# An audio tower's attention: sums of values in two quadrants, ranking scores in turns, and layer 0's ticks dealt by columns

## The chip, the cores and the metric

One core of a Trainium2 chip runs the kernel. The metric is the device time of one execution in microseconds (us); the time of the kernel before is the median of three runs.

## What is computed

The reference is a small audio tower of two layers over 4 sequences of 746 tokens with 128 channels. A convolution over five frames makes the tokens. Layer 0 is causal attention with 8 heads (two keys in three are kept beside the first four), then a product-key memory; layer 1 is attention over the 16 best keys of each query, then a gated expert layer.

```python
h = tok(x)                                   # 5-frame patches @ W, relu, batch norm
n = layernorm(h); q, k = rope(n @ Wq + bq), rope(n @ Wk + bk); v = n @ Wv + bv
h = h + softmax(mask(q @ k.T / 4)) @ v @ Wo + bo          # 8 heads of 16; causal, kept keys
n = layernorm(h); s = (n @ Wq.T + bq) . keys               # 8 heads, 2 halves, 128 sub keys
idx = top8(top8(s[0])[:, None] + top8(s[1])[None])         # 8 rows of 16384 for each head
h = h + sum(gelu(n . w_down[idx]) * softmax(best) * w_up[idx])
n = layernorm(h); x = n + depthwise_conv3(n); q, k, v = split(x @ w_qkv + b)
h = h + softmax(top16(q @ k.T / sqrt(128))) @ v @ w_o + b_o
n = layernorm(h); p = top2(softmax(n @ Wg)) normalised
h = h + sum over i of sum over experts of gelu((n * p_i) @ W1[e] + b1[e]) @ W2[e] + b2
```

## The kernel before

**Tiling.** A sequence of 750 (padded) tokens is six tiles of 125 rows, 24 tiles in all. An item is one head of one tile: 8 items a tile, 144 of layer 0 for the first three sequences (items 0 to 143), 48 more "late" ones for the fourth, 192 of layer 1. Keys stand in chunks of 125; of the kept keys the six tiles of a sequence see 1, 2, 3, 3, 4 and 4 chunks (`chunks0`), and in layer 1 all six.

**A head's way.** TensorE makes the scores (`scores0`, L484), VectorE adds the mask and takes the maximum (L1283), ScalarE takes the exponent (L920), TensorE transposes chunk by chunk (L519), ScalarE copies the transposes out (L958), TensorE sums the values: for each chunk one product of 17 columns (16 of the head and one of ones, for the divisor) with 125 rows' probabilities (L535). Such a product with 32-bit numbers is two records in the trace, a transpose one. `row = QUAD * (h % 4)` puts a head's sums into one quarter of 32 partitions of bank O, all chunks into the same. At the tile's end ScalarE copies bank O (`finish_copy`, L967), TensorE turns it (L545), VectorE divides (L1341, L1342), TensorE turns back (L552), ScalarE copies (L973), TensorE multiplies by the output weights (L561, L562) and VectorE adds (L1350). The first head of the next tile may not write bank O before that copy (`o_free`, L530).

**Order of the work.** Everything is written out by hand: each engine runs the same list of steps k from -10 to 200, with 8 steps for each tile of the product-key memory. In step k the tile g = (k + 10) // 8 is ranked: turned (L649), multiplied by the query weights (L657), scored against sub keys in two halves of four heads (`rank_scores`, L669), its best eight found on VectorE. Its 64 gathers of 125 rows are issued by POOL (L1820), in four rings of 16; VectorE takes the products (L1535), ScalarE scales rows (L1070), TensorE sums them (L690), which frees the ring. Layer 0's attention runs beside it as ticks: `tick0(n)` transposes item n - 1, sums the values of item n - 2 and makes the scores of item n + 1, and does what `at0` and `projecting0` hang on that tick (a tile's end, the projections L606 of the next sequence through bank F). `ticks0(k)` says which ticks stand in step k. Up to k = -2 that is fixed; the ticks 24 to 157 are dealt to the 56 steps -1 to 54 by their number, two or three each. From k = 57 on each step holds one head of layer 1 (`tick1`), and from k = 59 the late items go beside them. After step 200 the last 48 heads of layer 1 run without the memory, then the experts (L859, L874).

**Norms.** A tile of layer 0 must be normed ahead of its ranking. `NORMED` says after which tiles' ends this is done and for which tiles; each time takes a square root on ScalarE, with a load of its table (L904), and the exponent's table is loaded again after it.

Of the kernel before, what the change touches and what calls it, by code (L numbers as in the profile page):

```python
# [62 lines left out]
def audio_tower(nc, t):  # L63

    with ExitStack() as ctx:
# [13 lines left out]
        q_slot = [sb(f"q_slot{s}", [C, H * ROWS]) for s in range(Q_SLOTS)]  # L79
        o_sb = sb("o_sb", [C, 2, ROWS])  # L80
        qk_late = sb("qk_late", [C, T_PAD + KEYS0_PAD])
        v_late = sb("v_late", [ROWS, H, 4, VW])
        o_late = sb("o_late", [C, 2, ROWS])
        o_tok = sb("o_tok", [ROWS, C])
# [4 lines left out]
        ones_row = sb("ones_row", [1, ROWS])  # L89
        tokw = sb("tokw", [CONTEXT * D_IN, C])  # L90
        cols = sb("cols", [C, 64])
# [53 lines left out]

        O_W = 2 * ROWS
        LATE = 1
# [168 lines left out]

        NORMED = {0: (0, 1), 1: (1, 2), 2: (2, 3), 5: (3, 6), 11: (6, 12), 17: (12, 18)}

# [136 lines left out]
        def _(pe):  # L455
# [66 lines left out]
            def values(layer, n, closing):  # L522

                h, b = n % H, n // H // TPB
                v_n = values0(b) if layer == 0 else v_b[:, b % 2, :, :, :]
                if closing:
                    pe.wait_ge(pt_ready, 1)
                    pe.sem_inc(pt_ready, -1)
                if h == 0:
                    pe.wait_ge(o_free, 1)  # L530
                    pe.sem_inc(o_free, -1)  # L531
                last = n_chunks(layer, n) - 1
                row, column = QUAD * (h % 4), ROWS * (h // 4)
                for c in range(last + 1):
                    ins = pe.matmul(bank[BANK_O][row:row + VW, column:column + ROWS], v_n[:, h, c, :],  # L535
                                    pt[n % 2][:, ROWS * c:ROWS * (c + 1)], start=(c == 0), stop=(c == last))
                if h == H - 1:
                    ins.then_inc(o_ready, 1)

            def finish_turn(bk, late=0):  # L540
                pe.wait_ge(osb_ready[late], 1)
                pe.sem_inc(osb_ready[late], -1)
                take(bk)
                for f in range(2):
                    ins = pe.transpose(bank[bk][0:ROWS, C * f:C * (f + 1)], (o_sb, o_late)[late][:, f, :], ident[:, :])  # L545
                ins.then_inc(o_turned[late], 1)
# [35 lines left out]
            def late_values(k):  # L582
                for n in late_item(k, "values"):
                    h, last = n % H, chunks0[n // H] - 1
                    row = QUAD * (h % 4)
                    pe.wait_ge(late_pt_ready, 1)
                    pe.sem_inc(late_pt_ready, -1)
                    for c in range(last + 1):
                        ins = pe.matmul(bank[LATE][row:row + VW, 0:ROWS], v_late[:, h, c, :],
                                        late_pt[:, ROWS * c:ROWS * (c + 1)], start=(c == 0), stop=(c == last))  # L590
                    ins.then_inc(late_o, 1)

            def late_finish(k):
                for _ in late_tile(k, "turn"):
                    finish_turn(BANK_X, 1)
# [106 lines left out]
            for j in range(2 * B):  # L702
                b, f = divmod(j, 2)
                pe.matmul(bank[j][:, 0:HALF], tokw[:, :], patches[:, b, HALF * f:HALF * (f + 1)],
                          start=True, stop=True).then_inc(y_here, 1)
# [17 lines left out]
            def tick0(n):  # L723
# [4 lines left out]
                if n + 1 < ITEMS0:  # L728
                    scores0(n + 1)
                for _ in at0(n, "turn"):  # L730
                    finish_turn(BANK_F)
                for _ in at0(n, "back"):
# [13 lines left out]
            for n in range(SOLO):  # L746
                tick0(n)
            finish_turn(BANK_F)
            finish_back(BANK_F)
# [23 lines left out]
            def tick1_end(n, bk):  # L773
                for _ in at1(n, "turn"):
                    finish_turn(bk)
                for _ in at1(n, "back"):
# [62 lines left out]
            def last_piece(at):  # L839
                if at == LAST["turn"]:  # L840
                    finish_turn(BANK_SUM)
                if at == LAST["back"]:
# [49 lines left out]
        def _(act):  # L892
# [90 lines left out]
            def late_rest(k):  # L983
# [6 lines left out]
                for n in late_item(k, "copy"):  # L990
                    h = n % H
                    row = QUAD * (h % 4)
                    act.wait_ge(late_o, 1)
                    act.sem_inc(late_o, -1)
                    ins = act.copy(o_late[row:row + VW, h // 4, :], bank[LATE][row:row + VW, 0:ROWS])
                    if h == H - 1:
# [118 lines left out]
            def tick0(n, ranked=None):  # L1115
                if n < ITEMS0:
                    exp0(n)
                for _ in at0(n, "copy"):
                    finish_copy()
                for _ in at0(n, "move"):  # L1120
# [16 lines left out]
            for n in range(SOLO):  # L1137
                tick0(n)
            finish_copy()
            finish_back(BANK_F)  # L1140
# [14 lines left out]
            def between_items(n, fin, second):  # L1155
                for _ in at1(n, "copy"):
                    finish_copy()
                for _ in at1(n, "move"):
# [43 lines left out]
            for n in range(D_ITEMS, ITEMS1 + 2):  # L1202
# [9 lines left out]
                if n + 1 < ITEMS1:  # L1212
                    copy_scores(n + 1)
            finish_copy()

# [25 lines left out]
        def _(dve):  # L1241
# [359 lines left out]
            dve.memset(v_late[:, :, :, :], 1.0)  # L1601
            dve.memset(o_late[:, :, :], 0.0)
            for k in range(3):
# [33 lines left out]


            norm_stats(0, TPB)
            dve.wait_ge(rest_copied, 6)  # L1640
# [257 lines left out]
```

## Time and profile before

| | us |
|---|---|
| median of three runs | 2923.05 |
| lowest and highest run | 2911.89, 2926.96 |
| the profiled execution | 2915.02 |
| its span, first to last instruction | 2912.3 |
| busy in it: TensorE, VectorE, ScalarE, POOL | 2259.9, 2115.2, 1580.4, 1820.4 |
| granted TensorE clock, mean | 0.884 |

Busy shares are means over stages with different limits, so the table says only that no engine is full throughout. What a stage is worth is read from its own stretch of the trace: which engine is busy there, and which wait ends last. In the rows, PE is TensorE, PEld its weight loads, DVE VectorE, ACT ScalarE, POOL GpSimd; a name with q is the engine's sequencer, which waits for a semaphore on the line named.

### The profile page before, as it was taken

What the parts mean: (1) busy time and instruction counts of PE and PEld (TensorE: products, weight loads), DVE (VectorE), ACT (ScalarE), POOL (GpSimd) and SP (SyncE); (2) the same over time, 40 slices, a digit from 0 to 9 for tenths busy, and PEclk for the clock granted to TensorE, in tenths of its full rate; (3) what the DMA queues carried; (4) which work ended last, traced back from release to release, by engine and by line L of the source; (5) the groups of instructions that cost most, each with busy time, mean ns of one, the idle gap of its engine ahead of it and who ended that gap; (6) DMA issues with size and microseconds to landing.
All of it is one profiled execution on the core that took longest, in us unless ns stands there. A gap on an engine that the chain in (4) does not pass through costs nothing. (4 is left out here: it accounts for less than half of the span.)

```text
span 2912.3 us, 45932 instructions
## 1 busy us (share of the span) xinstructions
PE 2259.9 (78%) x11680; PEld 1537.7 (53%) x11680; DVE 2115.2 (73%) x8379; ACT 1580.4 (54%) x3469; POOL 1820.4 (63%) x1780
## 2 busy tenths in 40 slices
PE   4678778868677777777787777777776787889998
PEld 2445445545455555555565555555554555644444
DVE  3353655544678888888889888888976688867776
ACT  2344534554445566555566655555555466756665
POOL 0164756664777777777777777777774023356776
PEclk7788888788778998989999998989887899999999
DMA  3032323332333333333333333333332100000000
GB/s 69 27 94 63 106 77 95 97 97 67 104 105 104 104 103 104 102 97 104 101 102 103 104 104 92 102 100 104 104 102 66 60 3 2 2 1 4 7 4 7
DMA packets 91896, 217.87 MB, mean 75 GB/s; under 512 B 37664, under 2 KB 40891, under 8 KB 91397
## 3 DMA queue, kind: packets, MB, share of 16 engines
q0 software_dynamic: 73728, 201.42, 24.0%
q1 hardware_dynamic: 17503, 13.49, 1.9%
q8 instruction: 99, 1.62, 0.2%
q14 instruction: 144, 1.18, 0.1%
q10 hardware_dynamic: 422, 0.16, 0.0%
HBM read 210.35 MB, written 1.53 MB: 73 GB/s over the span
## 5 line engine op out<-in xcount | busy, mean ns | idle before, releaser
L1820 POOL DMA_INDIRECT arena<-in_tables,idx x1536 | 1503.3, 979 | 724.1 <-issue 455.4
L535 PE MATMUL psum<-att,v_b 125*17 125x125 f32 x3120 | 453.6, 298 | 34.1 <-PEq L531 34.1
L1070 ACT ACTIVATE arena<-arena,vals 125x128 f32<-125x128 f32 x1536 | 462.4, 389 | 15.6 <-ACTq L1066 10.7
L535 PEld LDWEIGHTS psum<-att,v_b 125*17 125x17 f32 x3120 | 302.9, 106 | 157.6 <-issue 96.2
L690 PE MATMUL psum<-arena,ident 125*125 125x128 f32 (+1 forms) x2624 | 371.3, 300 | 7.8 <-PEq L687 7.7
L1535 DVE CUSTOM_DVE_ANT_0 arena<-arena,xn 125x128 f32<-125x128 f32 x1536 | 340.6, 286 | 48.7 <-DMA arena<-in_tables,idx 45.3
L690 PEld LDWEIGHTS psum<-arena,ident 125*125 125x125 f32 x2624 | 335.8, 192 | 44.9 <-issue 29.6
L519 PEld LDWEIGHTS psum<-ident,att 125*125 125x125 f32 x1560 | 250.0, 217 | 168.2 <-issue 160.5
L938 ACT ACTIVATE att<-att,negmax 125x746 f32<-125x746 f32 x144 | 131.7, 914 | 361.0 <-ACTq L937 354.4
L495 PE MATMUL psum<-QK,q_slot 128*125 128x512 f32 x384 | 240.4, 712 | 95.7 <-PEq L494 95.5
L1836 POOL TENSOR_TENSOR att<-att 128x500 f32<-128x500 f32 x192 | 238.3, 1245 | 109.6 <-POOLq L1835 108.7
L519 PE MATMUL psum<-ident,att 125*125 125x125 f32 x1560 | 267.2, 306 | 47.4 <-PEq L513 47.1
L1795 DVE TENSOR_TENSOR att<-psum,arena 128x1000 f32<-128x1000 f32 x192 | 229.0, 1198 | 100.0 <-DVEq L1794 99.1
L1235 ACT ACTIVATE att<-att,cols 128x1000 f32<-128x1000 f32 x192 | 215.9, 1129 | 115.2 <-ACTq L1234 115.0
L1283 DVE CUSTOM_DVE_ANT_0 att<-psum,stage 125x375 f32<-125x375 f32 (+3 forms) x144 | 75.6, 526 | 268.4 <-DVEq L1280 267.8
L501 PE MATMUL psum<-QK,q_slot 128*125 128x234 f32 x384 | 135.1, 437 | 163.8 <-PEq L500 162.8
L1830 POOL TENSOR_TENSOR att<-att,stage 125x746 f32<-125x746 f32 x48 | 78.6, 1637 | 249.9 <-POOLq L1828 249.9
L874 PE MATMUL psum<-att,arena 128*128 128x500 f32 x384 | 194.1, 587 | 11.7 <-PEq L873 11.7
L920 ACT ACTIVATE att<-att,negmax 125x375 f32<-125x375 f32 (+3 forms) x144 | 84.6, 588 | 211.9 <-ACTq L919 211.7
L933 ACT COPY att<-psum 125x512 f32<-125x512 f32 (+1 forms) x288 | 134.9, 468 | 109.2 <-ACTq L932 106.7
L859 PE MATMUL psum<-xT,arena 128*128 128x500 f32 x384 | 192.5, 584 | 0.0
L501 PEld LDWEIGHTS psum<-QK,q_slot 128*125 128x125 f32 x384 | 67.8, 209 | 219.9 <-issue 219.7
(196 smaller groups left out, 3626.5 us busy)
## 6 DMA issues: line engine op xcount, KB each, us to landing
arena<-in_tables,idx POOLq DMA_INDIRECT x1536
q_slot<-QK SPq DMA_DIRECT2D x336, 7.8 KB
arena<-in_W SPq DMA_DIRECT2D x2, 2048.0 KB, 10.2
arena<-in_x SPq DMA_DIRECT2D x5, 186.5 KB
stage<-in_mask SPq DMA_DIRECT2D x1, 793.5 KB
q_slot<-qk_late SPq DMA_DIRECT2D x48, 7.8 KB
pkwq<-in_pkwq SPq DMA_DIRECT2D x1, 512.0 KB, 13.6
pkkeys<-in_pkkeys SPq DMA_DIRECT2D x1, 512.0 KB, 13.9
```

The lines of the kernel that those rows point to most:

```text
L495: pe.matmul(bank[s1_banks(n)][0:ROWS, :], lhsT, KT[:, 0:512], start=True, stop=True).then_inc(s_ready, 1)
L501: pe.matmul(bank[s1_banks(n) + alone(n)][0:ROWS, 0:T_REAL - 512], lhsT, KT[:, 512:T_REAL], start=True, stop=True).then_inc(s_ready, 1)
L519: ins = pe.transpose(dst, pr[n % 3][:, ROWS * c:ROWS * (c + 1)], ident[0:ROWS, 0:ROWS])
L535: ins = pe.matmul(bank[BANK_O][row:row + VW, column:column + ROWS], v_n[:, h, c, :], pt[n % 2][:, ROWS * c:ROWS * (c + 1)], start=(c == 0) ...
L690: ins = pe.matmul(sum_bank[:, 0:C * w], ident[0:ROWS, 0:ROWS], G[0:ROWS, c, r:r + w, C:2 * C] if w > 1 else G[0:ROWS, c, r, C:2 * C], star ...
L874: pe.matmul(y_bank[g % 2][:, 0:GROUP], w2[:, m, :], g_sum[m % FF_RING], start=(m == 0), stop=(m == FCH - 1)).then_inc(chunk_done, 1)
L1070: ins = act.activation(up, up, ACT.Copy, scale=vals[:, k:k + 1])
L1235: act.activation(zg[m % FF_RING], zg[m % FF_RING], ACT.Gelu, bias=col("b1", m)).then_inc(g_ready, 1)
L1535: ins = dve.tensor_tensor_reduce(down, down, xn2[:, g % 3, :], 1.0, 0.0, ALU.mult, ALU.add, xdot[:, k:k + 1])
L1795: dve.tensor_tensor(zg[m % FF_RING], bank[m % FF_RING][:, 0:GROUP].unsqueeze(1).to_broadcast([C, 2, GROUP]), gate[:, :, g * GROUP:(g + 1) ...
L1820: pool.indirect_dma_start(out=G[:, c, r, :], out_offset=None, in_=t["tables"], in_offset=bass.IndirectOffsetOnAxis(ap=idx[p][:, k:k + 1], ...
L1836: pool.tensor_tensor(g_sum[m % FF_RING], zg[m % FF_RING][:, 0, :], zg[m % FF_RING][:, 1, :], ALU.add).then_inc(gs_ready, 1)
```

## The change

- **Values.** Even chunks of a head go into one quadrant of bank O, odd chunks into the next one: a head has two quadrants, two heads fill 128 partitions, and a tile's sums take four groups of 125 columns instead of two. The late items do the same in their bank.
- **A tile's end.** The copy reads 500 columns. The two transposes become four products with a 128 x 64 matrix, which turn and add even and odd at once: `fold`, the sum of two halves of the identity, or `even_only` for a tile of one chunk, whose odd quadrants hold nothing. Layer 0, layer 1 and the late items get their place for it: `o_sb0`, `o_sb1`.
- **Ranking scores.** The loop takes the two halves of the array's rows (c = 0 and 1) in turns instead of four and four, and takes both banks first.
- **Ticks.** `ticks0` deals the same 134 ticks to the same 56 steps by the columns that TensorE streams (`columns0`), 159,860 in all, instead of by number. Tile 3 is normed by itself, tiles 4 and 5 together after it.

```diff
-        O_W = 2 * ROWS
+        O_W = 4 * ROWS
+        fold = tokw[:, 0:2 * QUAD]
+        even_only = ident[:, :].rearrange("p (h t d) -> p h t d", h=2, t=2)[:, :, 0, :]
+        odd_only = ident[:, :].rearrange("p (h t d) -> p h t d", h=2, t=2)[:, :, 1, :]
+        o_sb1 = S(3900, O_W).rearrange("p (f n) -> p f n", f=4)
+        o_late = o_sb0[:, :, :]
-        NORMED = {0: (0, 1), 1: (1, 2), 2: (2, 3), 5: (3, 6), 11: (6, 12), 17: (12, 18)}
+        NORMED = {0: (0, 1), 1: (1, 2), 2: (2, 3), 3: (3, 4), 5: (4, 6), 11: (6, 12), 17: (12, 18)}
+        def columns0(n):
+            def chunks(i):
+                return chunks0[i // H % TPB] if 0 <= i < ITEMS0 else 0
+            def turned(c):
+                return ROWS * c
+            def summed(c):
+                return ROWS * ((c + 1) // 2)
+            at_finish = sum(2 * C for stage in ("turn", "back", "out") for _ in at0(n, stage))
+            at_project = sum(TPB * ROWS // 2 for f in range(2) for _ in projecting0(n, 3 + f))
+            at_project += sum(T_PAD // 2 for part in PARTS for _ in projecting0(n, part))
+            at_project += sum(8 * C for _ in projecting0(n, PROJECT0_VALUES))
+            return ROWS + ROWS * chunks(n + 1) + turned(chunks(n - 1)) + summed(chunks(n - 2)) + at_finish + at_project
+        def columns0_until(n):
+            return sum(columns0(i) for i in range(TICKS_TILE1.stop, n))
         def ticks0(k):
...
-            j, n, total = k - C_STEPS.start, len(C_STEPS), TICKS0 + 1 - TICKS_TILE1.stop
-            return range(TICKS_TILE1.stop + total * j // n, TICKS_TILE1.stop + total * (j + 1) // n) if j < n else range(0)
+            j, n, total = k - C_STEPS.start, len(C_STEPS), columns0_until(TICKS0 + 1)
+            return range(*(next(i for i in range(TICKS_TILE1.stop, TICKS0 + 2) if columns0_until(i) * n >= total * part)
+                           for part in (j, j + 1))) if j < n else range(0)
             def values(layer, n, closing):
...
-                row, column = QUAD * (h % 4), ROWS * (h // 4)
+                column = ROWS * (h // 2)
                 for c in range(last + 1):
+                    row = QUAD * (2 * (h % 2) + c % 2)
                     ins = pe.matmul(bank[BANK_O][row:row + VW, column:column + ROWS], v_n[:, h, c, :],
-                                    pt[n % 2][:, ROWS * c:ROWS * (c + 1)], start=(c == 0), stop=(c == last))
+                                    pt[n % 2][:, ROWS * c:ROWS * (c + 1)], start=(c < 2), stop=(c >= last - 1))
-            def finish_turn(bk, late=0):
+            def finish_turn(o, one_chunk, bk, late=0):
                 pe.wait_ge(osb_ready[late], 1)
                 pe.sem_inc(osb_ready[late], -1)
                 take(bk)
-                for f in range(2):
-                    ins = pe.transpose(bank[bk][0:ROWS, C * f:C * (f + 1)], (o_sb, o_late)[late][:, f, :], ident[:, :])
+                for f in range(4):
+                    ins = pe.matmul(bank[bk][0:ROWS, 2 * QUAD * f:2 * QUAD * (f + 1)], o[:, f, :],
+                                    even_only if one_chunk else fold, start=True, stop=True)
             def rank_scores(half):
...
-                for c, bk in ((0, BANK_Y), (1, BANK_X)):
-                    take(bk)
-                    for hh in range(4):
+                take(BANK_Y)
+                take(BANK_X)
+                for hh in range(4):
+                    for c, bk in ((0, BANK_Y), (1, BANK_X)):
-            def finish_copy():
+            def finish_copy(o):
...
-                both(act.copy(o_sb[:, :, :], bank[BANK_O][:, 0:O_W].rearrange("p (f n) -> p f n", f=2)),
+                both(act.copy(o, bank[BANK_O][:, 0:O_W].rearrange("p (f n) -> p f n", f=4)),
                      o_free, osb_ready[0])
+            settle(dve.tensor_tensor(fold.rearrange("p (h d) -> p h d", h=2), even_only, odd_only, ALU.add))
```

The late items' `late_values` and their copy (49 partitions of two quadrants instead of 17) follow the same pattern.

**Where the ticks move.** By the change's own count, steps before held between 250 columns (step 53) and 5,131 (steps 4, 24 and 44), and steps 49 to 54 together 4,649; after, most hold between 2,500 and 3,400, with one to five ticks, and step 54 holds the last 13 ticks with 2,643 columns. The two places that follow show it on TensorE at the end of layer 0 and on ScalarE at tile 3's norm.

TensorE at the end of layer 0's ticks, before: the last heads' transposes (L519) and values (L535), tile 17's end (L545, L552, L561, L562), the memory's sums (L690), and the turn (L466) and projection (L627) of the first sequence for layer 1.

```order
L519 MATMUL psum<-ident,att 125x125 x4
L535 MATMUL psum<-att,v_b 17x125 x8
L657 MATMUL psum<-x2T,pkwq 128x125 x4
L545 MATMUL psum<-ident,o_sb 125x128 x2
L690 MATMUL psum<-arena,ident 125x256 x8
L669 MATMUL psum<-pkkeys,qhT 125x128 x8
L690 MATMUL psum<-arena,ident 125x256 x8
L552 MATMUL psum<-ident,o_tok 128x125
L561 MATMUL psum<-a0w,oT 125x128
L562 MATMUL psum<-rows,ones_row 125x128
L466 MATMUL psum<-ident,stage 128x125 x6
L627 MATMUL psum<-stage,a1w 128x375 x2
```

The same place after the change (transposes are L546 there, values L564, the turn of sums L574, back L582, out L591 and L592, the memory's sums L722, the projection L657).

```order
L546 MATMUL psum<-ident,att 125x125 x4
L564 MATMUL psum<-att,v_b 17x125 x4
L657 MATMUL psum<-stage,a1w 128x375 x2
L564 MATMUL psum<-att,v_b 17x125 x4
L722 MATMUL psum<-arena,ident 125x256 x8
L574 MATMUL psum<-tokw,o_sb 125x64 x4
L582 MATMUL psum<-ident,o_tok 128x125
L591 MATMUL psum<-a0w,oT 125x128
L592 MATMUL psum<-rows,ones_row 125x128
L657 MATMUL psum<-stage,a1w 128x375 x2
```

The last heads' values stood ahead of two of the memory's sums and of the sequence's turn; now they stand around its first projection, and tile 17's end follows in one step, with one block of the memory's sums (8 products of 256 columns) ahead of it and none within it.

ScalarE behind the end of tile 3, after the change: the exponents (L952), the copies of transposes (L990), the wider copy of sums (L999), and the root (L936) with the two table loads. Before, there is no root between tile 2's and that for tiles 3 to 5.

```order
L999 COPY o_sb<-psum 128x500
L990 COPY att<-psum 125x500
L1094 ACTIVATE gl<-gl 125x32
L952 ACTIVATE att<-att,negmax 125x500
L936 ACT_TABLE_LOAD
L936 ACTIVATE std<-std 125x1
L990 COPY att<-psum 125x500
L1103 ACTIVATE arena<-arena,vals 125x128 x3
L952 ACT_TABLE_LOAD
L952 ACTIVATE att<-att,negmax 125x500
```

One root, one table for it and one load of the exponent's table came in; the root that is left for tiles 4 and 5 takes two columns instead of three.

## Rows read from the trace of the kernel before

**Rows 1.** Stages: length; busy PE, PEld, DVE, ACT, POOL (instructions); granted clock; DMA share, GB/s.
```profile
148.00:800.00 652.00, 496.19 (x2315) 340.30 (x2314) 342.64 (x1994) 298.87 (x809) 411.89 (x430) 0.83 0.31 89
800.00:1300.00 500.00, 368.50 (x2221) 271.31 (x2220) 420.81 (x1879) 279.13 (x725) 382.41 (x386) 0.88 0.36 103
1300.00:2080.00 780.00, 603.00 (x3851) 451.08 (x3850) 681.01 (x3032) 456.33 (x1141) 580.68 (x590) 0.91 0.35 101
...
2312.00:2550.00 238.00, 197.94 (x1171) 143.67 (x1170) 196.15 (x382) 162.07 (x218) 75.06 (x46) 0.94 0.04 17
2560.00:2907.00 347.00, 334.33 (x841) 153.52 (x840) 246.18 (x241) 225.38 (x207) 238.30 (x192) 1.00 0.02 4
```

**Rows 2.** Waits, 148 to 800 us; columns: total, times, longest.
```profile
DVE att L1283 <- DVEq L1280: 226.3, 87, 12.5
ACT att L920 <- ACTq L919: 174.7, 84, 6.4
POOL arena L1820 <- issue: 128.6, 414, 1.5
ACT att L958 <- ACTq L955: 118.5, 82, 6.7
POOL arena L1820 <- POOLq L1817: 111.2, 14, 23.3
...
PE psum L606 <- PEq L458: 49.4, 18, 6.4
...
PE psum L535 <- PEq L531: 28.3, 14, 3.2
...
PE psum L627 <- PEq L458: 13.5, 1, 13.5
```

**Rows 3.** Busy time by stretches of steps: 10 to 13, 42 to 45, 49 to 54.
```profile
280.90:315.80 34.90, 24.41 (x108) 16.75 (x107) 23.62 (x154) 17.05 (x60) 20.66 (x22) 0.77 0.27 78
652.30:714.10 61.80, 51.61 (x214) 33.83 (x213) 30.67 (x161) 22.21 (x59) 30.47 (x32) 0.79 0.24 69
746.60:800.60 54.00, 28.69 (x131) 21.20 (x130) 38.90 (x231) 29.22 (x87) 41.20 (x43) 0.72 0.36 104
```

**Rows 4.** Groups by line and form, 148 to 800 us; columns: busy, mean ns, idle.
```profile
L535 PE MATMUL psum<-att,v_b 125*17 125x125 f32 x732 | 118.1, 306 | 28.3 <-PEq L531 28.3
...
L904 ACT ACT_TABLE_LOAD x8 | 10.3, 1283 | 7.8 <-ACTq L903 7.7
...
L545 PE MATMUL psum<-ident,o_sb 128*125 128x128 f32 x32 | 7.9, 338 | 2.3 <-PEq L458 2.3
...
L967 ACT COPY o_sb<-psum 128x250 f32<-128x250 f32 x16 | 5.6, 347 | 0.0
...
L910 ACT COPY xT<-psum 128x500 f32<-128x500 f32 x3 | 1.7, 576 | 2.6 <-ACTq L909 2.6
```

**Rows 5.** Timeline of PE, 563.2 to 564.2 us; columns: start, length, what.
```profile
563.21 0.38 PE L519 MATMUL psum<-ident,att 125*125 125x125 f32 x2
563.52 0.60 PE L535 MATMUL psum<-att,v_b 125*17 125x125 f32 x4
```

**Rows 6.** Timeline of PE's weight loads, the same microsecond.
```profile
563.52 0.33 PEld L535 LDWEIGHTS psum<-att,v_b 125*17 125x17 f32 x4
```

**Rows 7.** Timeline of PE, one half of the ranking scores.
```profile
566.15 1.68 PE L669 MATMUL psum<-pkkeys,qhT 64*125 64x128 f32 x16
```

**Rows 8.** Timeline of PE, the router's logits (eight columns each).
```profile
2437.91 1.48 PE L785 MATMUL psum<-wg,xT 128*125 128x8 f32 x12
```

**Rows 9.** Waits of POOL, 800 to 2230 us.
```profile
POOL arena L1820 <- POOLq L1817: 28.9, 38, 5.8
```

**Rows 10.** Waits of DVE, 1300 to 2080 us.
```profile
DVE m L1298 <- DVEq L1289: 22.3, 42, 2.8
...
DVE h_tok L1567 <- DVEq L1564: 10.3, 8, 1.9
```

**Rows 11.** Waits of DVE, 2312 to 2560 us.
```profile
DVE m L1329 <- DVEq L1289: 20.5, 21, 3.9
```

More of the change, by code:

```diff
@@ L79, in audio_tower @@
         q_slot = [sb(f"q_slot{s}", [C, H * ROWS]) for s in range(Q_SLOTS)]
[L80 removed]
+        o_sb0 = sb("o_sb0", [C, 4, ROWS])
         qk_late = sb("qk_late", [C, T_PAD + KEYS0_PAD])
         v_late = sb("v_late", [ROWS, H, 4, VW])
[L83 removed]
         o_tok = sb("o_tok", [ROWS, C])
@@ L89, in audio_tower @@
         ones_row = sb("ones_row", [1, ROWS])
-        tokw = sb("tokw", [CONTEXT * D_IN, C])
+        tokw = sb("tokw", [C, C])
         cols = sb("cols", [C, 64])
@@ L584, in late_values @@
                     h, last = n % H, chunks0[n // H] - 1
-                    row = QUAD * (h % 4)
                     pe.wait_ge(late_pt_ready, 1)
@@ L588, in late_values @@
                     for c in range(last + 1):
+                        row = QUAD * (2 * (h % 2) + c % 2)
                         ins = pe.matmul(bank[LATE][row:row + VW, 0:ROWS], v_late[:, h, c, :],
-                                        late_pt[:, ROWS * c:ROWS * (c + 1)], start=(c == 0), stop=(c == last))
+                                        late_pt[:, ROWS * c:ROWS * (c + 1)], start=(c < 2), stop=(c >= last - 1))
                     ins.then_inc(late_o, 1)
             def late_finish(k):
-                for _ in late_tile(k, "turn"):
-                    finish_turn(BANK_X, 1)
+                for tile in late_tile(k, "turn"):
+                    finish_turn(o_late, chunks0[tile % TPB] == 1, BANK_X, 1)
                 for _ in late_tile(k, "back"):
@@ L703, in _ @@
                 b, f = divmod(j, 2)
-                pe.matmul(bank[j][:, 0:HALF], tokw[:, :], patches[:, b, HALF * f:HALF * (f + 1)],
+                pe.matmul(bank[j][:, 0:HALF], tokw[0:CONTEXT * D_IN, :], patches[:, b, HALF * f:HALF * (f + 1)],
                           start=True, stop=True).then_inc(y_here, 1)
@@ L729, in tick0 @@
                     scores0(n + 1)
-                for _ in at0(n, "turn"):
-                    finish_turn(BANK_F)
+                for tile in at0(n, "turn"):
+                    finish_turn(o_sb0[:, :, :], chunks0[tile % TPB] == 1, BANK_F)
                 for _ in at0(n, "back"):
@@ L747, in _ @@
                 tick0(n)
-            finish_turn(BANK_F)
+            finish_turn(o_sb0[:, :, :], True, BANK_F)
             finish_back(BANK_F)
@@ L774, in tick1_end @@
                 for _ in at1(n, "turn"):
-                    finish_turn(bk)
+                    finish_turn(o_sb1, False, bk)
                 for _ in at1(n, "back"):
@@ L840, in last_piece @@
                 if at == LAST["turn"]:
-                    finish_turn(BANK_SUM)
+                    finish_turn(o_sb1, False, BANK_SUM)
                 if at == LAST["back"]:
@@ L991, in late_rest @@
                     h = n % H
-                    row = QUAD * (h % 4)
+                    begin = 2 * QUAD * (h % 2)
+                    end = begin + (VW if chunks0[n // H] == 1 else QUAD + VW)
                     act.wait_ge(late_o, 1)
                     act.sem_inc(late_o, -1)
-                    ins = act.copy(o_late[row:row + VW, h // 4, :], bank[LATE][row:row + VW, 0:ROWS])
+                    ins = act.copy(o_late[begin:end, h // 2, :], bank[LATE][begin:end, 0:ROWS])
                     if h == H - 1:
@@ L1118, in tick0 @@
                 for _ in at0(n, "copy"):
-                    finish_copy()
+                    finish_copy(o_sb0[:, :, :])
                 for _ in at0(n, "move"):
@@ L1138, in _ @@
                 tick0(n)
-            finish_copy()
+            finish_copy(o_sb0[:, :, :])
             finish_back(BANK_F)
@@ L1156, in between_items @@
                 for _ in at1(n, "copy"):
-                    finish_copy()
+                    finish_copy(o_sb1)
                 for _ in at1(n, "move"):
@@ L1213, in _ @@
                     copy_scores(n + 1)
-            finish_copy()
+            finish_copy(o_sb1)
             def last_piece(at):
@@ L1601, in _ @@
             dve.memset(v_late[:, :, :, :], 1.0)
-            dve.memset(o_late[:, :, :], 0.0)
             for k in range(3):
```

## The prediction, made before the changed kernel ran

> **What bounds the kernel now.** I read the windows by stage first [rows 1]. The stretch from 148 to 800 us is layer 0's attention beside the first product-key tiles: no engine is full there, TensorE is busiest with 496 of 652 us at a granted clock of 0.83. From 800 to 2230 the gathers run nearly without a break and VectorE is the fuller engine (681 of 780 us in the part shown). From 2312 to 2550 the last 48 heads run alone, VectorE and TensorE both over 80%. From 2560 TensorE is full (334 of 347) with work that the change hardly touches.
>
> Then the waits. POOL issues 64 gathers for each of 24 token tiles; in the first stretch one takes 411.9/430 = 0.96 us and 128.6/414 = 0.31 us of issue behind it [rows 1, 2], so a tile needs 81 us, and nothing can make that stream shorter. But POOL also waits 111.2 us in that stretch for rings and indices, against 28.9 us in all of 800 to 2230 [rows 2, 9]. Work that ends late there pushes the whole gather stream, and all behind it, to the right. So the gain is bounded by 111 us there, 29 us later, and what the heads that run alone give.
>
> What makes POOL wait is the pace of the steps. VectorE waits 226.3 us for scores from TensorE, ScalarE 174.7 us for VectorE's masked scores and 118.5 us for TensorE's transposes [rows 2]: the chain of a head goes round through TensorE, which itself waits 156 us, 49.4 of it for bank F between projections and 28.3 for the free bank of the values' sums. TensorE paces the stretch, not alone.
>
> **The change part by part, in the stretch from 148 to 800.** *Values.* There are 732 records at L535 for 366 products of a chunk, 118.1 us busy [rows 4]. At full clock two records more cost 0.22 us (two transposes 0.38 us, four records 0.60) [rows 5], 0.11 each, a record itself lasts 0.27 (0.38 - 0.11), and a head's last one trails by 0.16. With 122 heads' tails (19.5 us) off, a record costs (118.1 - 19.5)/732 = 0.135 us at this stretch's clock. Heads of 1, 2, 3, 3, 4, 4 chunks become 1, 1, 2, 2, 2, 2 pairs, if the two quadrants of a pair run at once: 154 of the 366 products vanish behind a partner, 308 records, -41.5 us. No row shows two column quadrants at work. The nearest is the ranking scores, where the two halves of the array's rows meet: 16 records took 1.68 us [rows 7], and one behind the other they would take 15 x 0.11 + 0.27 = 1.92. So two parts of the array do run at once where the queue reaches that far. Bounds: 0, and -41.5; I take the full value, since the row that is nearest shows overlap.
>
> The weight loads stand in the way of nothing: four loads at L535, all on the same 125 rows, lie within 0.33 us while their matmuls go on to 0.60 [rows 5, 6]. The Trainium skill (TensorE: Matmul & The Clock Gate, Part 3) says that a load overlaps with matmuls in flight only where the row groups differ; these rows do not agree with it. By that rule the two quadrants, which share all rows, would follow each other, and the sum would be the one of the second rival.
>
> *Ranking scores.* In pairs, 16 records take 7 x 0.11 + 0.27 = 1.04 us, 0.6 less; 14 halves in this stretch (224 records): -8 us. Both banks are now taken first; ScalarE frees BANK_X with the signal that is waited for anyway, and BANK_Y came free a half earlier, so this wait costs nothing; if BANK_Y were late, four matmuls would lose their head start, 0.4 us a half.
>
> *Turn at a tile's end.* Eight records with 125 weight columns replace two transposes, 16 times here (32 records at L545 [rows 4]). Narrow products are no cheaper: twelve records that stream eight columns took 1.48 us [rows 8], (1.48 - 0.27)/11 = 0.11 each. Six records more, at 0.135: 0.8 us, +13 us. Net for TensorE: -41.5 - 8 + 13 = -36.5 us. VectorE and ScalarE wait for it far more than it waits, so I let nine tenths show: -33 us. Bounds: half, -18, and with the records that ran at 1.2 GHz for full, -44.
>
> *ScalarE.* The copy of a tile's sums reads 500 columns instead of 250. Rows for such copies: 576 against 347 ns [rows 4], so +0.23 us, 16 times, and TensorE already waits for it at the next tile's first head (28.3 us in 14 waits [rows 2]): +3.5 us. One more norm group (tile 3 by itself) brings a square root with its table and the exponent's table back, 1283 ns each [rows 4]: +2.8 us. The late copy takes 49 partitions for 17, at the same column count: nothing. The wider memset and the sum of two halves of the identity come once, under 1 us, hidden in the start. SP's query loads keep their order and three slots; none shows among TensorE's waits, so nothing.
>
> *Dealing.* No work is added or removed; ticks move between steps. Before, four steps with 9 ticks (6,274 columns by the change's own count) took 34.9 us, four with 10 ticks (16,798 columns) 61.8, and some six at the end with 15 ticks (4,649 columns) 54.0 [rows 3]: 8.7, 15.5 and 9 us a step. Dealt evenly each of the 56 steps has 2,855 columns. If a step grew straight with its columns, this would bring 0. But between 775 and 1,570 columns a step it does not grow. With a floor of 9 us up to 2,000 columns and the slope from there to 4,200 (2.9 us per 1,000), an even step takes 11.5 us, and 56 of them 644 against the 652 of this stretch, which they fill: -8, and that I take. Bounds: 0 and, with the floor reaching to 2,300 columns (10.9 us a step), -43.
>
> Against it: the order of rows shows the last heads' values now beside the first convolved sequence's turn and projection, which before had the engines to themselves, and 13 ticks in one step, where tile 17 goes copy, turn, divide, back, out, add, root in one go. Its cover is the step's ranking and sums; I take +3, at worst the 13.5 us that TensorE now idles there once, at the first projection (L627) [rows 2].
>
> Sum of the stretch: -33 + 3.5 + 2.8 - 8 + 3 = -32 us, and POOL's wait falls from 111 to about 79.
>
> **Later.** From 800 to 2230, TensorE's halved values (six records less for each of 144 heads) hide behind gathers and VectorE. VectorE waits there for copied scores (22.3 us) and for the summed rows (10.3) [rows 10], both queued behind values on TensorE; a quarter of that returns, and POOL's 28.9 us allow it: -8 (bounds 0, -29). The 48 heads alone lose 48 x 6 x 0.11 = 32 us of TensorE's 198, but VectorE, 196 of 238 busy, waits only 20.5 us [rows 1, 11]: -4 (bounds 0, -20). In the last part one turn adds 0.7 us on a full TensorE: +1.
>
> Total -32 - 8 - 4 + 1 = -43. The profiled execution took 2915.0 us, its span 2912.3. It lies 8 us under the median of the three runs (2923.05) and inside their spread; I leave that difference to the range. **2915 - 43 = 2872 us.**
>
> **The rivals.**
> 1. *Everything pays at its good end*: values at the 1.2 GHz price and flat steps, -44 + 3.5 + 2.8 - 43 + 3 = -78 us in the stretch, -15, -6 and +1 later: 2817. For it: POOL's 111 us would allow it. Against: 56 steps must then keep within a few per cent of the gathers' 81 us per eight.
> 2. *No overlap of quadrants*: TensorE gets -8 + 13 = +5 us, the other terms make +1, and later comes only the +1: about 2922, no change. For it: no row shows it; against: the row halves do overlap.
> 3. *Slower: a quadrant switch empties the array.* Place: between two chunks at L535. The second transpose starts 0.11 us after the first, at 563.32, and the first value at 563.52 [rows 5]: 0.20 us, so the change from whole array to one quadrant costs 0.09. If each switch cost that, 244 switches in the stretch cost 26 us at the mixed clock instead of -41.5, TensorE's sum is +31 and +28 of it shows, +29 with the other terms; 720 switches from 800 to 2312 (65 us) hide behind VectorE but for +12, and half of the 240 after (22 us) shows, +10, with +1 for the last part: 2967. It decides if records in two quadrants start more than 0.11 us apart. The Trainium skill (TensorEngine Tiling, Key Properties) says that a change of mode drains the engine, not a change of tile; the 0.20 us agrees with its first half, and by it this rival would not come.
> 4. *The clock takes it back.* The granted clock is 0.72 to 0.79 in the windows of [rows 3] against 0.83 for the stretch. With less to do TensorE may stay longer at 1.2 GHz: at 0.77 its remaining 460 us cost +36, nine tenths of it shown, and 2904 is left. For it: the emptiest windows have the lowest clock. Against: 0.88 and 0.91 in the stretches after it, where TensorE is no busier [rows 1].
> 5. *The end of layer 0 piles up*, +13.5 instead of +3: 2882.
>
> **Chances.** Forecast 0.51 (own range 2845 to 2895), rival 1 0.12, rival 2 0.12, rival 3 0.06, rival 4 0.12, rival 5 0.07. Within 0.5%, about 15 us and what a measurement of this kernel can tell from no change: three quarters of rival 2 and half of rival 4, 0.15. Slower: rival 3 and the rest of rival 2, 0.09. Faster: the others, 0.76. The range 2815 to 2910 leaves out rivals 2 and 3 and the little that lies under rival 1.
>
> **What would show it.** Right: records of a pair start together, values' busy time in the first stretch near 75 us, POOL's waits there near 79 us, the first head of layer 1 some 32 us earlier, and a gather stretch as long as now. Wrong: values' records 0.11 us apart as before (rival 2) or further (rival 3); POOL's waits unchanged with a lower clock (rival 4); a TensorE gap of 10 us or more just before layer 1 (rival 5).

## The result, and the profile after

The changed kernel takes 2915.08 us (median of nine runs, 2903.54 to 2921.61) against 2926.96 for the kernel before, run beside it: a ratio of 0.9957, interval [0.9939, 0.9975]. The direction was right, but of the 43 us of the forecast a good quarter came, and the time lies above the range. The profiled execution has a span of 2901.7 us, 10.6 less than before, and a mean granted clock of 0.842 against 0.884.

The stages of the changed kernel, in the columns of [rows 1]:

```profile
152.50:795.00 642.50, 473.98 (x2415) 321.36 (x2413) 339.34 (x1967) 306.42 (x813) 420.64 (x439) 0.81 0.32 92
795.00:1290.00 495.00, 348.23 (x2289) 252.74 (x2288) 428.19 (x1938) 282.75 (x737) 373.35 (x378) 0.83 0.36 103
1290.00:2060.00 770.00, 561.10 (x3890) 412.20 (x3890) 672.07 (x2986) 448.78 (x1125) 574.56 (x583) 0.85 0.35 102
2294.00:2537.00 243.00, 186.96 (x1191) 130.32 (x1187) 195.78 (x381) 162.05 (x217) 75.17 (x46) 0.85 0.05 18
```

TensorE is busy for less time in each of them, and its clock is lower in each than in the same line of [rows 1]: 0.81 for 0.83, 0.83 for 0.88, 0.85 for 0.91, 0.85 for 0.94.

Groups of PE by line and form, 152.5 to 795 us (busy, mean ns, idle ahead):

```profile
L564 PE MATMUL psum<-att,v_b 125*17 125x125 f32 x732 | 79.4, 309 | 41.9 <-PEq L559 41.9
L511 PE MATMUL psum<-QK,q_slot 128*125 128x500 f32 x96 | 59.9, 709 | 0.0
...
L574 PE MATMUL psum<-tokw,o_sb 128*125 128x64 f32 x112 | 20.6, 350 | 0.0
...
L701 PE MATMUL psum<-pkkeys,qhT 64*125 64x128 f32 x224 | 18.2, 307 | 0.0
...
L574 PE MATMUL psum<-ident,o_sb 128*125 128x64 f32 x16 | 2.4, 304 | 0.0
```

The values (L564) fell from 118.1 to 79.4 us [rows 4], the turn at a tile's end (both rows of L574) rose from 7.9 to 23.0. The pairs show in PE's timeline, one head of four chunks:

```profile
521.56 0.38 PE L546 MATMUL psum<-ident,att 125*125 125x125 f32 x2
521.87 0.61 PE L564 MATMUL psum<-att,v_b 125*17 125x125 f32 x8
```

Eight records take 0.61 us, where four took 0.60 before [rows 5]. Their weight loads:

```profile
521.87 0.33 PEld L564 LDWEIGHTS psum<-att,v_b 125*17 125x17 f32 x8
```

The waits of 152.5 to 795 us (total, times, longest), to be held against [rows 2]:

```profile
DVE att L1316 <- DVEq L1313: 205.5, 88, 11.9
ACT att L952 <- ACTq L951: 155.5, 84, 5.2
...
ACT att L990 <- ACTq L987: 107.5, 83, 7.7
POOL arena L1853 <- POOLq L1850: 90.4, 18, 26.5
...
PE psum L636 <- PEq L485: 61.0, 17, 7.8
...
PE psum L564 <- PEq L559: 41.9, 14, 6.8
```

POOL waits 90.4 us instead of 111.2 (forecast: 79). TensorE waits longer for bank F (L636, 61.0 for 49.4) and for the free bank of the sums (L564, 41.9 for 28.3, and at most 6.8 for 3.2). The wait of 13.5 us ahead of layer 1's first projection is gone.

One of the waits for the sums' bank, in the timeline of all engines at 676 to 687 us:

```profile
676.16 1.02 PE L564 MATMUL psum<-att,v_b 125*17 125x125 f32 x6
676.35 0.58 ACT L990 COPY att<-psum 125x500 f32<-125x500 f32 x1 [2.21 <-ACTq L987]
...
677.81 4.78 ACT L1103 ACTIVATE arena<-arena,vals 125x128 f32<-125x128 f32 x16 [0.88 <-ACTq L1099]
...
678.51 0.60 PE L546 MATMUL psum<-ident,att 125*125 125x125 f32 x4
...
679.48 1.29 DVE L1519 TENSOR_TENSOR onehot<-onehot,i8f 125x512 f32<-125x512 f32 x2
...
683.15 0.23 DVE L1544 TENSOR_TENSOR w_pk<-w_pk,pk 125x64 f32<-125x64 f32 x1
683.67 0.68 DVE L1316 CUSTOM_DVE_ANT_0 att<-psum,stage 125x500 f32<-125x500 f32 x1 [0.30 <-DVEq L1313]
...
684.48 0.71 ACT L952 ACTIVATE att<-att,negmax 125x500 f32<-125x500 f32 x1 [1.89 <-ACTq L951]
...
685.10 0.56 ACT L999 COPY o_sb<-psum 128x500 f32<-128x500 f32 x1
...
685.91 1.02 PE L564 MATMUL psum<-att,v_b 125*17 125x125 f32 x8 [6.80 <-PEq L559]
```

The tile's last sums are complete at 677.2, and TensorE could go on at 679.1. But in ScalarE's order the copy (L999) stands behind two things. First come 16 scalings of the memory's rows (L1103), until 682.6; then the exponential (L952) of the copy's own tick, which waits 1.89 us for VectorE's mask (L1316), since VectorE is ranking until 683.4. So it is where the copy stands that costs 6.8 us, not the 0.23 us by which it became longer: 3.5 us of scalings after 679.1, 2.5 from there to the copy's start at 685.1, and 0.8 from its start until TensorE goes on.

### The profile page after: what moved, and what is told of

Read it like the earlier page. It is cut to its first block and busy times, and to the rows that moved or that the text cites. A ratio compares the mean times of both kernels' runs of the same rounds, so it can differ in the third digit from the quotient of the medians.

```text
span 2901.7 us, 46519 instructions
## 1 busy us (share of the span) xinstructions
PE 2159.3 (74%) x11968; PEld 1443.1 (50%) x11968; DVE 2114.8 (73%) x8381; ACT 1588.0 (55%) x3472; POOL 1819.3 (63%) x1780
## 5 line engine op out<-in xcount | busy, mean ns | idle before, releaser
L1103 ACT ACTIVATE arena<-arena,vals 125x128 f32<-125x128 f32 x1536 | 462.8, 390 | 9.3 <-ACTq L1099 4.9
L722 PE MATMUL psum<-arena,ident 125*125 125x128 f32 (+1 forms) x2624 | 379.7, 304 | 2.0 <-PEq L719 2.0
L722 PEld LDWEIGHTS psum<-arena,ident 125*125 125x125 f32 x2624 | 344.6, 196 | 40.1 <-issue 22.8
L546 PEld LDWEIGHTS psum<-ident,att 125*125 125x125 f32 x1560 | 267.7, 232 | 187.8 <-issue 180.8
L522 PE MATMUL psum<-QK,q_slot 128*125 128x512 f32 x384 | 264.9, 779 | 108.4 <-PEq L521 108.4
L546 PE MATMUL psum<-ident,att 125*125 125x125 f32 x1560 | 285.5, 321 | 54.8 <-PEq L540 52.5
L564 PE MATMUL psum<-att,v_b 125*17 125x125 f32 x3120 | 275.0, 303 | 47.6 <-PEq L559 47.6
L1316 DVE CUSTOM_DVE_ANT_0 att<-psum,stage 125x375 f32<-125x375 f32 (+3 forms) x144 | 75.6, 526 | 254.6 <-DVEq L1313 248.6
L564 PEld LDWEIGHTS psum<-att,v_b 125*17 125x17 f32 x3120 | 153.3, 105 | 142.2 <-issue 115.3
L952 ACT ACTIVATE att<-att,negmax 125x375 f32<-125x375 f32 (+3 forms) x144 | 84.6, 588 | 192.9 <-ACTq L951 192.5
L1354 DVE SCALAR_TENSOR_TENSOR att<-att 125x250 f32<-125x250 f32 (+1 forms) x432 | 159.8, 413 | 32.5 <-DVEq L1350 32.0
```

Source lines behind the costliest of these rows:

```text
L522: pe.matmul(bank[s1_banks(n)][0:ROWS, :], lhsT, KT[:, 0:512], start=True, stop=True).then_inc(s_ready, 1)
L546: ins = pe.transpose(dst, pr[n % 3][:, ROWS * c:ROWS * (c + 1)], ident[0:ROWS, 0:ROWS])
L722: ins = pe.matmul(sum_bank[:, 0:C * w], ident[0:ROWS, 0:ROWS], G[0:ROWS, c, r:r + w, C:2 * C] if w > 1 else G[0:ROWS, c, r, C:2 * C], star ...
L1103: ins = act.activation(up, up, ACT.Copy, scale=vals[:, k:k + 1])
```

## The experiments

Two theories ran through the experiments. K: with less to do TensorE is granted a lower clock, so what the split of the values saves is lost again. W: the saved time is there, but TensorE's waits for ScalarE's copy and for bank F catch it. Beside them stood D in the first runs, that the dealing itself costs, and later C, that the longer turn and the wider copy eat the gain. Each ratio is to the kernel before, run on the same chip.

### The change taken apart

e1_values_rank is the change without the dealing and with the norm groups of before; e2_values_only has the split of the values alone, e3_deal_only the dealing and the norm groups alone, e4_rank_only the ranking scores in turns alone. e5_rank_deal joins the latter two:

```diff
-                for c, bk in ((0, BANK_Y), (1, BANK_X)):
-                    take(bk)
-                    for hh in range(4):
+                take(BANK_Y)
+                take(BANK_X)
+                for hh in range(4):
+                    for c, bk in ((0, BANK_Y), (1, BANK_X)):
...
-            return range(TICKS_TILE1.stop + total * j // n, ...)
+            return range(*(next(i for i in ... if columns0_until(i) * n >= total * part) ...))
```

Expected, in the order e1 to e5:

> The change without its dealing (ticks by number, tile 3 normed with 4 and 5). Theory W (TensorE's saved time turns into its own waits for the sums' copy and for bank F, 28.3 and 49.4 us before, 41.9 and 61.0 after): the dealing then did its -8 or more, and this kernel is 5 to 10 us slower than the change, 0.998 of before. Theory D (the dealing itself costs: steps with one tick, 13 ticks in step 54): this kernel is faster than the change, 0.99 of before, and layer 1 starts 10 us or more earlier than with the change (810 us). Theory K (the saved records let TensorE stay at 1.2 GHz): the clock is 0.84 as with the change, not 0.88.

> Only the values in two quadrants, with the four turned products and the copy of 500 columns. By the prediction's own terms -41.5 + 13 for TensorE, nine tenths of it shown, + 3.5: -22 us in the first stretch, -12 later, 0.988 of before. Theory W: a third of that, 0.996, with the waits for the sums' copy (L559) and bank F up by 10 us each. Theory K: 0.996 with those waits as before and the clock down to 0.84.

> Only the dealing by columns and the norm of tile 3. By the prediction -8 + 2.8 + 3 = -2 us: 0.999 of before, POOL's waits from 148 to 800 us near 109. Theory D: 5 to 15 us slower, 1.002 to 1.005. If the evening itself is what the change gained: 0.996, POOL's waits near 95.

> Only the ranking scores in turns: 16 records in 0.87 us from first to last start against 1.41. By the prediction -7 us in the first stretch and some more later: 0.997 of before. Theory W or K: the half microsecond is waited away, 0.9995, no difference.

> The kernel before with the ranking scores in turns and the dealing of the change, without the split of the values. Theory K (with less to do TensorE is granted a lower clock, so what the values' split saves is lost again, and its longer turn and copy cost on top): this beats the whole change; the ranking alone gave -11 us and the dealing alone -1, so 2905 to 2914 us, ratio 0.992 to 0.996, clock 0.87 or more. Theory W (the values' split does pay, but its time is caught by TensorE's waits for ScalarE's copy and for bank F): without the split the dealing has nothing to deal with, 2914 to 2920, ratio 0.996 to 0.998, slower than the whole change.

| | median, us | ratio | interval | granted clock |
|---|---|---|---|---|
| e1: values and ranking | 2921.98 | 0.9990 | 0.9974 to 1.0006 | 0.837 |
| e2: values alone | 2930.84 | 1.0024 | 1.0007 to 1.0041 | 0.841 |
| e3: dealing alone | 2924.36 | 0.9995 | 0.9978 to 1.0011 | 0.876 |
| e4: ranking alone | 2914.68 | 0.9957 | 0.9938 to 0.9976 | 0.869 |
| e5: ranking and dealing | 2911.74 | 0.9949 | 0.9933 to 0.9964 | 0.875 |

The clock is that of the profiled execution. The split of the values by itself makes the kernel slower by some 5 us (medians) to 7 (ratio). The ranking in turns alone gives what the whole change gives, and without the split the other two parts are no worse than with it (0.9949 against 0.9957, intervals overlapping). The kernels with the split, the whole change among them, have a clock of 0.828 to 0.842 in all their runs, the others here 0.869 to 0.887.

K has the clock of e1 and e2 right, and in e2 the waits that W expected to be 10 us longer each are 32.8 us at the sums' bank and 49.8 at bank F (28.3 and 49.4 before). But e2 was to come to 0.996 by both theories, and is slower than that. In e4 both expected nothing, and the prediction's own 0.997 came nearer. e5 lies in K's range and not in W's. The whole change is faster than e1, by 7 us (medians) to 10 (ratios), as W expected of e1, so the dealing does something when the split is there; the two intervals only just touch. D, which had e1 faster than the change and e3 slower than before, is out.

### The copy ahead of the exponential

e6_rank_deal_copy is e5 with ScalarE's copy of the sums moved ahead in its tick, e7_all_copy the whole change with the same edit, e12_rank_copy e4 with it:

```diff
             def tick0(n, ranked=None):
-                if n < ITEMS0:
-                    exp0(n)
                 for _ in at0(n, "copy"):
                     finish_copy()
+                if n < ITEMS0:
+                    exp0(n)
```

Expected, in the order e6, e7, e12:

> The same, with ScalarE's copy of a layer 0 tile's sums ahead of the exponential of that tick instead of behind it, so that TensorE finds the sums' bank free at the next tile's first head (28.3 us in 14 waits in the kernel before). W: most of these waits go from the path, -10 us against the run without it. K: VectorE's masks and bank F end last anyway, 0 to -4 us against the run without it, though the wait at the values all but vanishes.

> The whole change, with that copy ahead of the exponential. W: of the 41.9 us in 14 waits two thirds come back, about 2888 us, ratio 0.987. K: the wait goes, the time does not follow: 2908 to 2915, ratio 0.994 to 0.996, granted clock still near 0.84.

> The kernel before with rank scores in turns and the early copy, without the dealing: what the dealing is worth once TensorE does not wait for the copy. The forecast's -8 for the dealing gives 2890 us (ratio 0.988), the -3 that it showed beside the ranking alone 2885 (0.9865). If dealing only moved the same waits to other ticks, no difference: 2882 (0.9855).

Measured: e6 2882.45 us, 0.9854 [0.9830, 0.9879]; e7 2885.0, 0.9855 [0.9828, 0.9883]; e12 2903.2, 0.9924 [0.9897, 0.9951]. The waits of PE and POOL in e6, 144.4 to 766.2 us:

```profile
PE psum L628 <- PEq L480: 65.9, 18, 10.8
PE psum L541 <- PEq L535: 35.4, 22, 6.7
...
PE psum L557 <- PEq L553: 9.0, 8, 2.9
```
```profile
POOL arena L1844 <- POOLq L1841: 65.7, 17, 18.3
```

W is right about the copy: the wait at the sums' bank falls to 9.0 us (40.8 in e5), the time by 29 us, POOL's wait by 24.5 (90.2 in e5); K's expectation of 0 to -4 missed, and W's -10 was a third of it. And e7 gains 30 us in the same way and ends where e6 does, so the split as a whole is worth nothing with the wait away either, at a clock of 0.838 against 0.877: there K's side holds, although its time for e7 (2908 to 2915) was wrong and W's 2888 near.

By stages the split is not worth nothing: in the profiled executions e7 takes 6.9 us more than e6 up to step 54 (628.8 for 621.9), 5.8 less from there to the heads alone (1504.9 for 1510.7) and 4.8 more in the heads alone (252.9 for 248.1). In the last of these the same 94 records of scores take longer, first e6, then e7:

```profile
L517 PE MATMUL psum<-QK,q_slot 128*125 128x512 f32 x94 | 54.3, 661 | 3.2 <-PEq L516 3.2
```
```profile
L522 PE MATMUL psum<-QK,q_slot 128*125 128x512 f32 x94 | 59.5, 719 | 3.4 <-PEq L521 3.4
```

The early copy does not take the whole wait. At the place shown above for the changed kernel, e7 still waits 3.41 us, as the copy starts right behind the 16 scalings:

```profile
665.04 4.79 ACT L1103 ACTIVATE arena<-arena,vals 125x128 f32<-125x128 f32 x16 [0.88 <-ACTq L1099]
...
669.74 0.55 ACT L999 COPY o_sb<-psum 128x500 f32<-128x500 f32 x1
...
670.55 1.02 PE L564 MATMUL psum<-att,v_b 125*17 125x125 f32 x8 [3.41 <-PEq L559]
```

No run moved the copy ahead of the scalings too.

The dealing is the other find. Without the early copy it gives 3 us (e4 to e5), which the overlapping intervals do not tell from nothing; with it 20.7 (e12 to e6, intervals apart), more than the 8 of the forecast; all three expectations for e12 were too low. Dealing lengthened the wait at the sums' bank from 29.9 us in 14 (at most 3.3) in e4 to 40.8 in 14 (at most 6.9) in e5; the early copy takes 17 us off that wait in the one and 32 in the other, and 11.5 and 29.3 off the time. Why dealt ticks meet VectorE's ranking in a worse place was not tried by itself.

### How much the values' products are worth

e8_values_twice is the whole change with every product issued twice; e11_half_values is e6 with the odd chunks' products left out (so its sums lack those chunks), and with nothing added for it. e10_split_layer0 is e7 with pairs in layer 0 only, e9_split_beside with pairs only in layer 1's heads beside the gathers. The late heads keep their pairs in e9 and e10; their products are neither doubled in e8 nor left out in e11:

```diff
 e8
-                for c in range(last + 1):
+                for c in list(range(last + 1)) * 2:
 e11
-                for c in range(last + 1):
+                for c in range(0, last + 1, 2):
 e9 (e10 returns True if layer == 0 else False)
+        def in_pairs(layer, tile):
+            return False if layer == 0 else tile < D_ITEMS // H
-                column = ROWS * (h // 2)
+                column = ROWS * (h // 2 if pairs else h // 4)
-                    row = QUAD * (2 * (h % 2) + c % 2)
+                    row = QUAD * (2 * (h % 2) + c % 2 if pairs else h % 4)
...
```

Expected, in the order e8 to e11:

> The whole change with every product of the values issued twice (the second pass starts its sums anew, so the result is that of one pass): some 79 us of TensorE more in layer 0 and 195 us more later, over twice what the split took away. K: the granted clock rises with the work, to 0.87 or more from 800 to 2290 us and 0.92 in the heads alone, and hides most of it: 2910 to 2930 us, ratio 0.995 to 1.001. W: the work is simply added where TensorE paces: +30 us or more in layer 0 and +10 in the heads alone, 2955 us or more, ratio 1.01 or more, at whatever clock.

> The whole change with the early copy, but the values in pairs only for layer 1's heads beside the gathers; layer 0 and the 48 heads alone have their sums, copy and turn as before (layer 0's late heads keep the pairs). K: the first stretch is that of the run without a split (622 us, clock 0.85), the stretch from there to the heads alone gets the 4 to 6 us that the split showed there, the heads alone go back to 248: 2874 to 2881 us, ratio 0.982 to 0.9845, against 2882.45 without any split and 2885.0 with all of it. Rival C (the split pays by itself in every stretch, and what eats it is the longer turn and the wider copy): no better than the whole, 2885 or more.

> The whole change with the early copy, but the values in pairs only in layer 0. K: the stretch of layer 0 is 4 to 8 us longer than without the split at a lower clock (0.80 against 0.85), everything from there as without it: 2884 to 2892 us, ratio 0.986 to 0.988. The forecast's own sizes, with the copy's wait gone (-41.5 of values, +13 of turn): 28 us of TensorE less, 2860 us or under, ratio 0.977.

> The kernel before with rank scores in turns, dealing and early copy, and with the products of the odd chunks left out altogether: sums, copy and turn are as before, nothing is added, and TensorE has 50 us less in layer 0 and some 100 less later. K: the granted clock falls to 0.84 or less, and the time by 10 us at most from 2882.45: 2872 to 2885, ratio 0.981 to 0.986. C: nothing eats the gain now, so nine tenths of the 50 us show: 2840 us or less, ratio 0.971.

| | median, us | ratio | interval | granted clock |
|---|---|---|---|---|
| e8: products twice | 2929.93 | 1.0014 | 0.9997 to 1.0030 | 0.885 |
| e9: pairs beside the gathers | 2872.5 | 0.9827 | 0.9803 to 0.9850 | 0.859 |
| e10: pairs in layer 0 | 2883.15 | 0.9853 | 0.9824 to 0.9882 | 0.872 |
| e11: half the products | 2880.83 | 0.9857 | 0.9827 to 0.9887 | 0.844 |

The sharpest is e11: a kernel with half of the products gone and nothing in their place is no faster than e6 (intervals all but equal). PE by line and form in layer 0's stretch, first e6 (144.4 to 766.2 us), then e11 (142.6 to 765.4):

```profile
L557 PE MATMUL psum<-att,v_b 125*17 125x125 f32 x732 | 113.2, 296 | 9.0 <-PEq L553 9.0
...
L541 PE MATMUL psum<-ident,att 125*125 125x125 f32 x363 | 73.3, 316 | 35.6 <-PEq L535 35.4
L506 PE MATMUL psum<-QK,q_slot 128*125 128x500 f32 x96 | 56.9, 677 | 0.0
```
```profile
L557 PE MATMUL psum<-att,v_b 125*17 125x125 f32 x424 | 77.3, 306 | 8.7 <-PEq L553 8.7
L541 PE MATMUL psum<-ident,att 125*125 125x125 f32 x363 | 76.2, 326 | 40.7 <-PEq L535 40.3
L506 PE MATMUL psum<-QK,q_slot 128*125 128x500 f32 x96 | 61.0, 721 | 0.0
```

The products lose 35.9 us; the same 96 score records (L506) last 721 ns instead of 677, and most of TensorE's other work lengthens too, so that its busy time falls by 15.3 us only (the windows below). Counted record by record against the trace's granted clock, a transpose (L541) lasts 284 ns at 2.4 GHz and 442 to 443 at 1.2 GHz in both runs; 74 of the 363 start at the lower level in e6, 97 in e11. So more of the same work ran at the lower level. Those 15.3 go into waits: the transposes wait 4.9 us more for probabilities, and so on. The windows of layer 0's stretch and of the heads alone, e6 and then e11:

```profile
144.40:766.20 621.80, 476.23 (x2317) 325.12 (x2315) 338.98 (x1965) 300.25 (x813) 424.10 (x442) 0.85 0.33 95
2276.90:2525.00 248.10, 207.39 (x1228) 150.73 (x1227) 199.89 (x391) 166.22 (x223) 78.61 (x48) 0.93 0.04 17
```
```profile
142.60:765.40 622.80, 460.98 (x2010) 305.06 (x2008) 338.86 (x1965) 301.10 (x814) 422.84 (x443) 0.82 0.33 95
2264.80:2517.00 252.20, 189.45 (x917) 128.03 (x915) 199.80 (x391) 165.61 (x223) 78.69 (x48) 0.85 0.04 17
```

The first stretch is equally long. The heads alone take 4 us longer with 18 us less of TensorE: VectorE is busy for the same 199.8 us and idles 52 instead of 48, while TensorE's clock is 0.85 for 0.93. Between the two stretches e11's profiled execution, the fastest of its four (2870.5 us, median 2880.8), is 11 us shorter (1499.5 for 1510.7), the one place where the missing products show. C gave 2840 us or less and is out: with nothing added there is still no gain in the whole. K's numbers hold, but in layer 0's stretch with two causes, not one: some 21 of the 35.9 us go back by the clock, 15 into TensorE's own waits.

e8 shows the other direction: with all products done twice the clock is that of the kernel before (0.885), the heads alone are back at 248.9 us, and 3,120 records more cost some 15 us in all. K's range of times held it, W's 2955 or more is out; in layer 0 the stretch still grew by 20 us over the changed kernel's, so there the work is not hidden altogether. e10, 1 us below K's range, has the longer first stretch that K expected (629.0 us at 0.81), but from there to the heads alone it takes 1503.3 us and not as long as without pairs. In e9 the first stretch is that of e6 (621.9 us), the one from there to the heads alone takes 1496.5 us against 1510.7 at a clock of 0.83, and the heads alone 245.5: pairs gave something only there, and without the loss in the heads alone (252.9 in e7). How much of it layer 1's pairs gave stays open: e10, with the late heads' pairs alone there, is 7 us shorter too, and e9's profiled execution is the fastest of five, 9 us under the median. At 2872.5 us, 1.5 below K's range, e9 beats both kernels of this case, and C's 2885 or more is out here too; against e6 (0.9827 to 0.9854) the intervals overlap.

## Why the prediction was wrong

**Right.** TensorE's sum for layer 0: values -38.7 us (forecast -41.5), ranking 29.7 to 18.2, -11.5 (-8), turn +15.1 (+13), net -35.1 against -36.5. Two quadrants run fully side by side, so rivals 2 and 3 are out. The Trainium skill (TensorE: Matmul & The Clock Gate, Part 3) says that a weight load overlaps with matmuls in flight only where the row groups differ; the pairs share all rows, and do not agree with it: the eight loads of the head shown lie within 0.33 us, its eight records within 0.61. That such pairs would follow each other was the prediction's own inference. The pile before layer 1 (rival 5) did not come: TensorE's longest wait there is 3.7 us, and the 13.5 of before are gone.

**The step that failed: "nine tenths show".** VectorE and ScalarE do wait for TensorE more than it waits, but that did not turn its saved work into time. Of the 35.1 us only 22.2 are seen in TensorE's busy time (496.2 to 474.0); the other 12.9 went into the same work at a lower clock. And the stretch became shorter by 10.6 us only (653.0 to 642.4, from the ranking of step -2 to that of step 54), since TensorE's idle time in the windows of the rows grew by 12.7 (155.8 to 168.5). The runs divide this: the ranking in turns gives 11 us alone, the split nothing or less, measured in three ways (e2 alone, e6 against e7, and e11 without its costs). In layer 0's stretch the split even costs 7 us (e7 and e10 against e6, profiled executions). That the direction came out right is therefore luck: the term that was to give most gave nothing in the whole, and a smaller one, the ranking's -8, gave the 11 us.

**The clock.** This is rival 4, held at 0.12 on the ground that the clock was 0.88 and 0.91 in later stretches where TensorE is no busier [rows 1]. Those fell as well, to 0.83 and 0.85. The rival looked at the first stretch alone; the fall was smaller there (0.81, not 0.77) and larger behind it. How much of the split would show at an unchanged clock can't be tried, since no run could hold the clock; that TensorE's waits took 12.7 us more says that it would not be nine tenths.

**"ScalarE: +3.5".** The wait for the copy was priced by the length of the copy. It is set by where the copy stands: behind an exponential that waits for VectorE, and in the longest wait behind 16 scalings as well. It rose by 13.6 us (28.3 to 41.9). The dealing made it longer, and the forecast's -8 for the dealing, in itself too small (-20.7 in e12 to e6), was caught there. The copy's place cost 30 us in the changed kernel that one moved line gives back (e7), 11.5 without the dealing (e4 to e12).

**Later.** From step 54 to the heads alone -11.9 us (forecast -8). The heads alone +6.6 (forecast -4): 254.6 for 248.0 at 0.83 instead of 0.93, the clear case of a saving on TensorE that makes a stage longer. The start up to the first ranking and the steps to -2 took 4.7 us more (forecast: hidden), the last part +0.5. With -10.6 in the first stretch this makes -10.7, and the spans differ by 10.6.

## What to carry to other kernels

Price a wait for a buffer by what stands ahead of the releasing instruction in its engine's order, not by that instruction's length, and move it ahead where its own inputs are ready. Where TensorE idles a quarter of the time, do not book saved matmuls as time before one run shows what the granted clock does: leaving half of the products out shows how little a layout that saves them everywhere can bring. Try a change's parts alone and in pairs: here one part gave all of the gain, one was worth nothing in the whole, and a third showed 20 us once another wait was away, where alone it showed none.

## What the runs showed of the hardware

Products into two column quadrants of the array, on the same 125 rows, ran at the same time: eight records in 0.61 us, four in 0.60 before. The mean granted clock went with the amount of that work: 0.87 to 0.88 with the products one behind the other, 0.84 with all of them in pairs or half of them gone, 0.86 to 0.87 with pairs in one part of the kernel, 0.885 with pairs done twice. The heads alone took 251.8 to 254.6 us at 0.83 to 0.86 with pairs issued once or half of the products there, and 245.5 to 248.9 at 0.92 to 0.95 in the other runs but one: 251.4 us at 0.925 in e12, whose cause is open.
